# One latent cross-attention layer rebuilt as a single unrolled program

**Profile.** How to read it: one execution, slowest core, us unless ns; L and a number is a source line. 1 busy time by engine, 2 the same in 40 slices (tenths; PEclk the granted TensorE clock), 3 DMA queues, 4 the chain that set the end, 5 groups by cost and what they waited for, 6 DMA issues and landing times. The chain is left out here.

```text
span 1953.8 us, 28382 instructions
## 1 busy us (share of the span) xinstructions
PE 1705.3 (87%) x9336; PEld 1304.0 (67%) x9336; DVE 1281.5 (66%) x3544; ACT 832.9 (43%) x2000; POOL 316.8 (16%) x323
## 2 busy tenths in 40 slices
PE   5287885369949999889998999998899999989998
PEld 2175653238835666589996666665699999965664
DVE  6968742658856663537875766665688888855543
ACT  3755654232224444446564333322433333345543
POOL 4766651010020000004444100000000000010000
PEclk9588897679979999899999999999999999999999
DMA  3000000000049988300014665472000100022211
GB/s 106 1 12 1 1 1 1 10 5 0 0 126 156 162 158 148 84 6 1 1 48 144 126 143 111 87 152 63 22 2 1 23 2 1 1 77 44 41 41 38
DMA packets 58287, 104.88 MB, mean 54 GB/s; under 512 B 9247, under 2 KB 13447, under 8 KB 58152
## 3 DMA queue, kind: packets, MB, share of 16 engines
q1 hardware_dynamic: 56968, 101.76, 24.1%
q10 hardware_dynamic: 1184, 1.44, 0.3%
HBM read 100.75 MB, written 2.42 MB: 53 GB/s over the span
## 5 line engine op out<-in xcount | busy, mean ns | idle before, releaser
L1291 ACT ACTIVATE L_xattn_prob<-L_xattn_ps_s,L_xattn_less 128x154 f32<-128x154 f32 (+1 forms) x384 | 195.0, 517 | 272.1 <-DVE L_xattn_less L1330 271.9
L1257 PE MATMUL L_xattn_ps_o<-L_xattn_values,L_xattn_probT 128*128 128x128 f32 (+1 forms) x1920 | 245.8, 275 | 0.5 <-DVE x_tokens L1378 0.5
L1257 PEld LDWEIGHTS L_xattn_ps_o<-L_xattn_values,L_xattn_probT 128*128 128x128 f32 (+1 forms) x1920 | 229.4, 192 | 0.8 <-issue 0.7
L766 PE MATMUL L_ffn_ps_acc<-L_ffn_hidden,L_ffn_down 128*128 128x512 f32 x448 | 228.3, 593 | 0.7 <-DVE L_ffn_hidden L903 0.4
L261 PE MATMUL L_ffn_ps_h<-L_ffn_x_high,L_ffn_up_high 128*128 128x512 f32 x312 | 222.6, 714 | 5.5 <-POOL L_ffn_up_low L694 5.5
L1330 DVE TENSOR_REDUCE L_xattn_less<-L_xattn_ps_s 128x1 f32<-128x616 f32 (+1 forms) x192 | 153.4, 799 | 88.8 <-PE L_xattn_ps_s L263 86.7
L887 DVE TENSOR_TENSOR L_ffn_gated<-L_ffn_middle,L_ffn_ps_h 128x512 f32<-128x512 f32 x132 | 90.6, 686 | 96.7 <-PE L_ffn_ps_h L263 56.8
L903 DVE TENSOR_TENSOR L_ffn_hidden<-L_ffn_middle,L_ffn_share 128x512 f32<-128x512 f32 x128 | 88.9, 709 | 97.2 <-ACT L_ffn_middle L836 80.2
L829 ACT ACTIVATE L_ffn_middle<-L_ffn_ps_h 128x512 f32<-128x512 f32 x132 | 77.8, 598 | 165.0 <-PE L_ffn_ps_h L263 163.1
L2957 PE MATMUL L_ffn_ps_acc<-L_ffn_hidden,L_ffn_down 128*128 128x512 f32 x272 | 140.8, 602 | 8.3 <-ACT L_ffn_hidden L3015 8.0
L261 PE MATMUL L_xattn_ps_s<-L_xattn_keys_T_high,L_xattn_x_high 128*128 128x308 f32 x384 | 133.4, 347 | 5.2 <-DVE L_xattn_x_low L1319 3.1
(11 more groups left out here) (525 smaller groups left out, 3664.8 us busy)
## 6 DMA issues: line engine op xcount, KB each, us to landing
L_ffn_share<-L_ffn_shares SPq DMA_DIRECT2D x96, 512.0 KB, 14.9
L_ffn_share_rest<-L_ffn_shares SPq DMA_DIRECT2D x32, 512.0 KB, 11.3
L_ffn_share<-L_ffn_shares SPq DMA_DIRECT2D x32, 256.0 KB, 3.5
L_ffn_up<-L_ffn_ups SPq DMA_DIRECT2D x15, 512.0 KB, 5.6
L_ffn_down<-L_ffn_downs SPq DMA_DIRECT2D x7, 512.0 KB, 7.1
L_ffn_down<-L_ffn_downs SPq DMA_DIRECT2D x8, 256.0 KB, 5.6
l_cos<-dft_cos SPq DMA_DIRECT2D x1, 1024.0 KB, 6.2
l_sin<-dft_sin SPq DMA_DIRECT2D x1, 1024.0 KB, 7.6
```

What stands on the lines that cost most here:

```text
L766: pe.matmul(ps_acc[:], down(c), hidden[:, n % HIDDEN, :], start=(c == 0), stop=(c == N - 1 and kind != "gelu")).then_inc(hid_used, 1)
L1257: mm = pe.matmul(ps_o[:, 0:DIM], probT[0:rows, n % 2, c, :], values[0:rows, base + c, :], start=(G == 1 or u == 0) and c == 0, stop=(G == ...
L1291: ins = nc.scalar.activation(out, scores, ACT.Exp, bias=less[:, n % 2, g:g + 1], accum_out=total[:, n % 2, g:g + 1])
```

**Starting point.**

| what | value |
|---|---|
| median of three runs | 1958.98 us |
| the profiled execution's own time | 1955.87 us |
| its span in the profile | 1953.8 us |
| TensorE busy | 1705.3 us (87%) |
| VectorE busy | 1281.5 us (66%) |
| ScalarE busy | 832.9 us (43%) |
| GpSimd busy | 316.8 us (16%) |
| mean granted TensorE clock | 0.937 |

**Task.**

```python
def _L1_xattn_ref(x, latents, mask, ...):   # x: context 4x154x96, latents: 4x512x128
    xn = layernorm(x, ln_x_g, ln_x_b)
    ln = layernorm(latents, ln_l_g, ln_l_b)
    q = ln @ Wq.T
    kv = jnp.concatenate([xn @ Wkv.T, ln @ Wlkv.T], axis=1)
    k, v = (kv[..., :INNER], kv[..., INNER:])
    q, k, v = (split_heads(q), split_heads(k), split_heads(v))      # 2 heads of 64
    qn = rmsnorm(q, qn_g) * SCALE
    kn = rmsnorm(k, kn_g)
    attn = jnp.einsum('bhid,bhjd->bhij', qn, kn)
    attn = jnp.where(full_mask[:, None, None, :], attn, -jnp.finfo(attn.dtype).max)
    attn = jax.nn.softmax(attn, axis=-1)
    out = jnp.einsum('bhij,bhjd->bhid', attn, v)
    out = out.transpose(0, 2, 1, 3).reshape(b, m, INNER)
    return out @ Wo.T + bo
...
    x = x + jnp.tanh(g_xattn[1]) * _L1_xattn_ref(ctx_768, _layernorm(x, axis=-1), mask_BxS2_bk0, ...)
    x = x + jnp.tanh(g_ffn[1]) * _L1_ffn_ref(_layernorm(x, axis=-1), ...)   # sigmoid router, 4 of 8 groups, 8 of 64 experts
```

**Patch.** The four programs of the attention become two. The context program also folds the output projection and the layer's gate into the value weights of each head, so that the values are 128 wide per head, VectorE scales the two heads' weighted sums by their shares and adds them straight onto `x`, and the output program goes. The token program is unrolled over the 16 tiles; a tile's two heads are scored from the 64 partitions of each head (rows 0 to 63 and 64 to 127) without zeroed rows. The projections of blocks 0 and 1 open the program, those of blocks 2 and 3 are spread over tiles 3, 4, 7 and 8, two tiles at a time. The root mean square's reciprocal is computed on VectorE with integer operations and three Newton steps, the scaling by it on GpSimd, and the gains are applied when the turned queries and keys are copied. ScalarE takes over some copies of the turned probabilities. `moe1` is replaced by `moe`, and its opening (weights, norm, router, routing, shares of block 0) runs in the token loop from tile 2 to 15; the first weight group is now 10 units.

```diff
+        self.first = {"relu2": shared + 8, "swiglu": shared, "gelu": 8}[kind]
 
     def group_of(self, c):
-        per = 8 // self.ups
-        return 0 if c < self.shared else (c - self.shared) // per + (1 if self.shared else 0)
+        return 0 if c < self.first else (c - self.first) // (8 // self.ups) + 1
 
     def groups(self):
         per = 8 // self.ups
-        first = [(0, self.shared)] if self.shared else []
-        return first + [(self.shared + g, per) for g in range(0, 32, per)]
...
-def latent_attention(nc, m, a):
+def latent_attention(nc, m, a, o):
     with ExitStack() as ctx:
         sb = lambda n, s: ctx.enter_context(nc.sbuf_tensor(f"lat_{n}", s, FP32))
-        kT = sb("kT", [DIM, BATCH + 1, L1_KEYS])
-        v = sb("v", [PART, BATCH * 6, DIM])
-        qT = sb("qT", [DIM, (TILES + 2) * 2 * PART])
-        masked = sb("masked", [PART, ALLKEYS + KEYS])
-        latent_context(nc, m, a, kT, v, masked)
-        latent_projections(nc, m, a, kT, v, qT, masked)
-        latent_tokens(nc, m, kT, v, qT, masked)
-    latent_output(nc, m, a)
-
-
-def latent_context(nc, m, a, kT, v, masked):
+        kT = sb("kT", [DIM, BATCH, L1_KEYS])
+        v = sb("v", [PART, BATCH * 6, 2 * DIM])
+        masked = sb("masked", [PART, ALLKEYS])
+        w = sb("w", [DIM, 4 * DIM])
+        latent_context(nc, m, a, kT, v, masked, w)
+        latent_tokens(nc, m, a, kT, v, masked, w, o)
...
+                act.wait_ge(folded, 1)
+                nc.scalar.activation(w[:, DIM:].rearrange("c (h d) -> c h d", h=2), ps_v[0:CDIM, 0:2, 0:DIM], ACT.Copy,
+                                     scale=m.gate[0:CDIM, 1:2]).then_inc(fold_kept, 1)
+                act.wait_ge(folded, 2)
+                nc.scalar.activation(w_lat[:, 2 * DIM:].rearrange("c (h d) -> c h d", h=2), ps_v[:, 2:4, 0:DIM], ACT.Copy,
+                                     scale=m.gate[:, 1:2]).then_inc(fold_kept, 1)
...
+                pe.wait_ge(fold_in, 48)
+                for n, (weight, rows_out) in enumerate(((wv, CDIM), (wlv, DIM))):
+                    for h in range(2):
+                        mm = pe.matmul(ps_v[0:rows_out, 2 * n + h, 0:DIM], weight[head(h), :], wo[head(h), :], start=True, stop=True)
+                    mm.then_inc(folded, 1)
...
+def latent_tokens(nc, m, a, kT, v, masked, w, o):
+
+
+    J, LATE = PER_BLOCK, 9
     with ExitStack() as ctx:
...
+        def pair_at(i):
+
+            t, part = divmod(i + 1, J)
+            return (t + 1, part) if t >= 1 and part < 2 and t + 1 < BLOCKS else None
+
+        def turned_at(i):
+            t, late = divmod(i - 2, J)
+            return t + 1 if late == 0 and t + 1 < BLOCKS else None
...
+                def project(t, j, bank):
+                    pe.matmul(bank, m.xt[:, (J * t + j) * PART:(J * t + j + 1) * PART], w[:], start=True, stop=True).then_inc(p_ready, 1)
+
+                def turn_qk(t):
+                    pe.wait_ge(normed, t + 1)
+                    for n in range(2):
+                        for j in range(J):
+                            mm = pe.transpose(ps_a[:, n, j * PART:(j + 1) * PART], qk[:, t % 2, j, wide(n)], m.ident[:])
+                        mm.then_inc(qk_turned, 1)
+
+                def scores(i):
+                    t = i // J
+                    if i % J == 0:
+                        pe.wait_ge(q_kept, t + 1)
+                        pe.wait_ge(k_kept, t + 1)
+                    if i:
+                        pe.wait_ge(prob_ready, 2 * i)
+                    for at, count in ((0, SEQ), (SEQ, KEYS)):
+                        for h in range(2):
+                            mm = pe.matmul(ps_s[:, h, at:at + count], qT[head(h), i * PART:(i + 1) * PART],
+                                           kT[head(h), t, at:at + count], start=True, stop=True)
+                            if at:
+                                mm.then_inc(s_ready, 1)
...
+                def prepare(i):
+                    if pair_at(i):
+                        t, part = pair_at(i)
+                        copies_done(i - 1)
+                        for j in range(2):
+                            project(t, 2 * part + j, ps_a[:, j, :])
+                    if turned_at(i) is not None:
+                        copies_done(i - 1)
+                        turn_qk(turned_at(i))
+
+                def open_block(i):
+                    if i == 8:
+                        copies_done(i - 1)
+                        pe.wait_ge(o.normed, J)
+                        for j in range(J):
+                            mm = pe.transpose(ps_b[:, j * PART:(j + 1) * PART], m.xn[:, j, :], m.ident[:])
+                        mm.then_inc(o.turned, 1)
...
+                def weighted(i):
+                    pe.wait_ge(first_kept, i + 1)
+                    pe.wait_ge(second_kept, 2 * i + 1)
+                    if i:
+                        pe.wait_ge(o_kept, i)
+                    else:
+                        pe.wait_ge(v_kept, 2)
+                    if i % J == 0 and i:
+                        pe.wait_ge(v_kept, 2 + 2 * (i // J - 1) if i // J >= 2 else 2)
+                    for h in range(2):
+                        if h:
+                            pe.wait_ge(second_kept, 2 * i + 2)
+                        for c, (at, rows) in enumerate(CUT):
+                            mm = pe.matmul(ps_o[:, wide(h)], probT[0:rows, i % 2, h, c, :], v[0:rows, i // J * 6 + c, wide(h)],
+                                           start=(h == 0 and c == 0), stop=(h == 1 and c == 5))
+                    mm.then_inc(pv_done, 1)
...
+                def keep_turned(i):
+                    act.wait_ge(t_ready, 2 * i + 2)
+                    if i >= 2:
+                        act.wait_ge(pv_done, i - 1)
+                    if i >= LATE:
+                        nc.scalar.activation(probT[:, i % 2, 0, 0:4, :], ps_a[:, 0, :].rearrange("p (c t) -> p c t", c=4), ACT.Copy).then_inc(first_kept, 1)
+                    nc.scalar.activation(probT[0:CTX_CHUNK, i % 2, :, 4:6, :], ps_b[0:CTX_CHUNK, :].rearrange("p (h c t) -> p h c t", h=2, c=2),
+                                         ACT.Copy).then_inc(second_kept, 1)
+                    nc.scalar.activation(probT[:, i % 2, 1, 0:4, :], ps_a[:, 1, :].rearrange("p (c t) -> p c t", c=4), ACT.Copy).then_inc(second_kept, 1)
...
+                for i in range(-1, TILES):
+                    if i + 1 < TILES:
+                        if i >= 1:
+                            act.wait_ge(t_ready, 2 * i)
+                            act.wait_ge(share_ready, i)
+                        exponential(i + 1, 0)
+                    if pair_at(i):
+                        t, part = pair_at(i)
+                        tiles = slice(2 * part, 2 * part + 2)
+                        act.wait_ge(qk_kept, 2 * (t - 1) + part + 1)
+                        keep_values(t, tiles, ps_a).then_inc(v_kept, 1)
+                        if part == 0:
+                            act.wait_ge(inv_ready, t - 1)
+                        squared(t, tiles)
+                    if i + 1 < TILES:
+                        exponential(i + 1, 1)
+                    if i < 0:
+                        continue
+                    if turned_at(i) is not None:
+                        keep_keys(turned_at(i))
+                    if i == 8:
+                        act.wait_ge(o.turned, 1)
+                        nc.scalar.activation(m.xt[:, 0:BLOCK], ps_b[:], ACT.Copy).then_inc(o.xt_kept, 1)
+                    if i == 15:
+                        act.wait_ge(o.share_turned, 1)
+                        nc.scalar.activation(o.shareT[:, 0, :], ps_b[0:o.E, :], ACT.Sqrt).then_inc(o.share_kept, 1)
+                    keep_turned(i)
+                    if i == 2:
+                        o.cast_weights(act)
+                    if i == 6:
+                        o.root(act)
+                    if i == 9:
+                        o.exponential(act)
...
+                def over_rms(t):
+
+                    step(dve.tensor_reduce(ms[:], sq[:, t % 2].rearrange("p j (g d) -> p (j g) d", d=L1_DH), AX.X, ALU.add))
+                    step(dve.tensor_scalar(ms[:], ms[:], 1.0 / L1_DH, 1e-16, ALU.mult, ALU.max))
+                    step(dve.tensor_scalar(bits[:], ms[:].bitcast(mybir.dt.int32), 1, None, ALU.logical_shift_right))
+                    step(dve.tensor_scalar(guess[:], bits[:], -1.0, HALF_BITS, ALU.mult, ALU.add))
+                    y = guess[:].bitcast(FP32)
+                    for n in range(3):
+                        step(dve.scalar_tensor_tensor(half[:], y, -0.5, ms[:], ALU.mult, ALU.mult))
+                        step(dve.tensor_tensor(half[:], half[:], y, ALU.mult))
+                        out = y if n < 2 else inv[:, t % 2, :]
+                        ins = dve.scalar_tensor_tensor(out, half[:], 1.5, y, ALU.add, ALU.mult)
+                        if n < 2:
+                            step(ins)
+                    ins.then_inc(inv_ready, 1)
...
+                def maxima(i):
```

(159 more changed lines are left out.)

841 lines of the change are left out of this document (121 added, 720 removed).

**Effect.** Change in run time: -2.8%.

The changed kernel takes 1903.76 us (median of four runs, 1902.98 to 1906.07), beside 1959.23 us for the kernel before in the same series; the ratio is 0.9724, 95% interval 0.9706 to 0.9742, so 2.8% faster. Its profiled span is 1901.6 us, 52.2 us shorter. It came out inside the predicted range, 1893 to 1926 us.

What follows compares the result with a forecast made beforehand. The program was taken as one stream through TensorE, so attention's time before the experts' steady rate is paid in full. 18 + 42 less 4 to 18 gives 42 to 56 us off, taken as 50: 1909 us, 8 in 10 between 1893 and 1926.

Steps and rivals of the forecast that it cites:

- the head of the attention: Layer 1's attention, from first projection to first scores: only two blocks projected ahead, weights already there; first scores 18 us earlier.
- the token loop: Loop of layer 1's attention: 106 us before, 110 to 124 us after, so 4 to 18 us more.
- the stretch from the loop's end to the experts' third unit: Output projection, norm, routing and shares take 51.5 us; with all that inside the loop about 9 left, 42 saved.
- the three microseconds a tile: Token loop: VectorE's routing as three dependent microseconds a tile, within about 14 us added with projections, turns and opening.
- the tile with paired scores: Token loop: a tile that cost 6.2 us costs 5.6 with pairing, 6.7 without, and 6.0 to 6.9 with waits.
- the slow case: Token loop with one score buffer per head: steps one after another, 12.2 us a tile, 195 us loop, about 1988 us.
- ready weights: Head of the attention: the projections' weights are already there; part of the 18 us, without a size of its own.
- Scoring the two heads side by side: Token loop: two heads' scores on 64 rows each, side by side, make a tile 1.2 us less.
- The wider values: Token loop: values twice as wide, their 0.12 us a piece should hardly grow; about 0.5 us a tile.
- 14 us: Token loop: projections, turns and opening inside it and VectorE's routing add about 14 us to 96 to 110 us.

**Why the prediction was right, and which steps were off.**

The prediction was 1909 us, between 1893 and 1926, and the time is 1903.76. It was summed from three stretches: the head of the attention, up to the first scores, 18 us shorter; the token loop 4 to 18 us longer; and the stretch from the loop's end to the experts' third unit 42 us shorter. The direction and the three stretches were right. The first term was 9 us too small and the third 6 us too large, so that the sum is nearer than its terms are by luck; and the three microseconds a tile that the second term has for VectorE's routing did not come. Two of its small sums are off by rounding, without effect: the tile with paired scores is 5.5 us by its own terms and not 5.6, and the parts of the slow case's 12.2 us add up to 12.0.

**The main cause of the gain.** Half of it is the experts' opening, moved into the attention's token loop: with the opening and the old expert program put back behind the loop the kernel took 0.9863 of the time before in place of 0.9724, 27 us more (24.8 by the profiled spans). It gains because norm, router, routing and shares of the first block are a chain of small dependent steps in which TensorE mostly waited, 8.27 us for the norm, 13.15 for the routing and 8.04 for the shares before the change, while in the loop VectorE has room beside TensorE. The first two of these waits, before:

```profile
550.32 1.24 PE L2889 MATMUL L_ffn_ps_m<-ident,x_norm 128*128 128x128 f32 x4 [8.27 <-DVE x_norm L3081]
...
572.22 1.06 PE L2904 MATMUL L_ffn_ps_m<-ident,L_ffn_work 128*64 128x128 f32 x4 [13.15 <-DVE L_ffn_work L3127]
```

The loop's length barely noticed it: 117.5 us with it, 114.9 without. The other large part is the scores: with both heads scored from the same 64 partitions the kernel took 16.6 us longer, and the token loop grew by 28 us over the 106.0 before, rather than by 11.5. Folding the output projection into the values, alone in the kernel before, gave a ratio of 0.9985 (0.9969 to 1.0001), which noise could be; some 8 us are its worth by working out and not by a run. These prices overlap and aren't meant to add up to the gain.

**The head of the loop, said to be 18 us earlier: 26.9 us in the trace.** From the first projection to the first scores 17.1 us pass in place of 35.6, 18.5 less, which is the predicted term. What was left out: the context program is 3.4 us shorter (25.6 to 22.2 us from the norm's turning to its end) though it computes more. The traces show that its last turning no longer waits (5.32 us before), now that the values' products stand between it and the keys; no run has this edit alone. The forecast named ready weights but gave them no price: the gap ahead of the projections fell from 3.62 us, a wait for their weights, to 1.08. And 2.4 us lie in untouched code ahead, which is chance. Part of the 18.5 us is paid back in the loop: with all four blocks projected ahead, the first scores come 20.9 us later, counted from the norm's turning, and the loop is 12.6 us shorter, 8.3 us net; the whole kernel took 0.9780 of the time before, 11 us more than as changed (5 to 17).

**The token loop, said to be 4 to 18 us longer: 11.5.** Scoring the two heads side by side was sized at 1.2 us a tile and gives 1.0 to 1.1 (2.34 us over 128 rows before and 2.43 on one half of the array, 1.33 on two halves). The Trainium skill, page "TensorEngine Tiling (Array Packing)", says that tiles of the array work independently (section "Tiling Modes") and that a small dimension of 64 gives up to 2 times (section "Overview"); the trace agrees, with starts of two products 6 ns apart (441.662 and 441.668 us) and a factor of 2.43/1.33 = 1.8. The wider values were put at 0.5 us a tile more; start to start they take 2.7 to 2.8 us for both heads where two units took 2.6, so 0.1 to 0.2. The pieces' cost doesn't follow their columns here: 0.112 us from one to the next at 64 columns wide and at 128. The step that failed here is that VectorE's routing would add three dependent microseconds to a tile. The tiles beside its last parts start 6.48, 5.55 and 5.51 us apart, where a plain one takes 5.51. TensorE waits 1.40 us for the router's result to be copied and 1.93 us for the last step of the routing, and the whole opening costs the loop 2.6 us (4.4 if one early tile is left out, which ran at a lower granted clock in the kernel without the opening). The forecast put 14 us down for projections, turns, opening and routing together and didn't split them. Taken out one at a time, the projections and turns of two blocks shortened the loop by 12.6 us and the opening with its routing by 2.6, so most of that term is the projections and turns.

**From the loop to the third unit, said to be 9 us: 15.4.** Here the step failed that saw only the shares. The third unit's had landed by 524.95 us, when VectorE takes it. But ScalarE, which squares that unit, stands from 524.7 to 533.91 in front of the cast of weight group 1, which its program has ahead of the unit. ScalarE's timeline in the changed kernel:

```profile
524.12 0.63 ACT L823 ACTIVATE L_ffn_hidden<-L_ffn_middle 128x512 f32<-128x512 f32 x1
533.91 1.06 ACT L778 ACTIVATE L_ffn_up_high<-L_ffn_up 128x1024 fp32r<-128x1024 f32 x1 [9.16 <-DMA L_ffn_up<-L_ffn_ups]
534.88 1.65 ACT L823 ACTIVATE L_ffn_hidden<-L_ffn_middle 128x512 f32<-128x512 f32 x3
```

The transfer it waits for is issued at 521.17 us, when the expert program begins, behind the loads of the first shares, and lands at 533.89; from 520 to 536 us the DMA engines are busy for all of the time. With the cast moved behind three units, the third unit came 8.5 us after the loop, close to the 9 predicted, but the weights then held TensorE for 4.44 us a little later, and the time didn't measurably change. So ScalarE's order places the wait, and the late transfer of the weights is what makes it. That an earlier load of group 1 would take the wait away is likely by this and not shown: it wasn't tried.

**The strongest way to be slower, a chain of 12.2 us a tile, did not come.** That case ran scores, mask and maximum, exponential, turning, copies and values one after another. The first two tiles show it in part, at 6.06 us from scores to scores with TensorE idle for 3.47 and 1.39 us. From then on the weighted sum of the tile before and the turning fill the time of the maxima and exponentials.

**What to carry to other kernels.**

A stage that is a chain of small dependent steps is best laid into a neighbour that another engine bounds: it cost 2.6 to 4.4 us there and 28.8 more from the loop's end to the third unit where it stood alone. Work of the bounding engine is paid in full there, 12.6 us of loop for two blocks' projections and turns; what its place saved, 8 to 11 us, are the waits around it. After such a move, look at the first instruction of each in-order engine in the next stage and at the transfer that it waits for, since that is where the next wait stands.

**What the runs showed of the hardware.**

- Products on partitions 0 to 63 and on 64 to 127 ran at the same time in both orders that were tried. With the heads alternating, the first two of a tile started 6 ns apart (441.662 and 441.668 us). With all of head 0's products issued ahead of head 1's, the two of 512 columns still started 13 ns apart (441.024 and 441.037 us), and eight pieces took 1.40 us; on the same half they took 2.51. A profile's record doesn't name the head, so which product is which is read from the starts and the columns. The Trainium skill, page "TensorE: Matmul & The Clock Gate", section "Step-by-step: what each phase is for", says that only weight loads are pulled ahead and "The MATMULs themselves stay in program order". Here the four pieces of 512 columns, two of each head, had all started by 441.571 us, and the first of 154 columns started at 441.989, though head 0's product of 154 columns stands before head 1's of 512 in the program. So for different halves the measurement differs, and it decides.
- A weighted sum's pieces, 128 rows by 128 columns of weights, took 0.112 us from start to start with 64 columns streamed and 0.112 with 128.
